# Capsule routing on eight cores: the item table laid out, loaded and waited for by score chunks, a new list of stages, and six merged semaphores

### What does this kernel compute?

```python
mask = (seq != 0)                      # seq: 512 users x 200 items of 12500
u = (emb_table[seq] @ s_w + s_b)       # per user, item and capsule (K = 4), 128 wide
capsule_b = 0
for _ in range(3):
    capsule_b = where(mask == 0, -10000, capsule_b)
    c = softmax(capsule_b over the capsules)
    v = squash(sum over the items of c * u)
    capsule_b += u . v
interest = v                           # 4 capsules of 128 per user
w = softmax(interest . emb_table[seq[:, -1]])
final = sum over the capsules of w * interest
score = final @ emb_table.T            # 512 x 12500
```

### What does the change do?

Four things change. The transposed table is laid out in DRAM and in SBUF by score chunk (for chunk j the four quarters' columns side by side), so that one chunk's columns are contiguous in each row. It is loaded in 7 transfers, one for each chunk (917,504 bytes for six of them), still behind the last gather, each with its own semaphore; the first score stage that uses a chunk waits for that chunk alone. The list of stages is new: among other moves, two score chunks of group 0 stand ahead of `routes:1.1` (three before), and the others stand in pairs between later stages of group 1. Three pairs of semaphores (six) that guarded two neighbouring VectorE instructions become three that count both, which takes three waits by themselves out of VectorE's loop.

```diff
--- before.py
+++ after.py
@@ -67,8 +67,6 @@

 CHUNK = 448

-TABLE_PIECES = 20
-EARLY_PIECES = 0
 ROWS_UNDER_WAY = 3


@@ -101,32 +99,32 @@


 ORDER_TEXT = """
-newest:0.0 masked_first:0.0 newest_copy:0.0 share_bias:0.0 split_low:0.0 turn:0.0 turn_copy_even:0.0 first:0.0
-turn_copy_odd:0.0 masked_first:1.0 share_bias:1.0 split_low:0.1 turn:0.1 turn_copy_even:0.1 first:0.1
...
-match_sum:0.2 high:1.1 mid:1.1 low:1.1 square:1.1 least:0.2 turn_back:1.1 spread_bias:1.1 log:1.1 one_plus:1.1
-back_copy:1.1 length:1.1 project:1.1 attention:0.2 denominator:1.1 inverse:1.1 factor:1.1 gain:0.2 spread_factor:1.1
-add_parts:1.1 masked_sum:1.1 final:0.2 scale:1.1 accumulate:1.1 final_copy:0.2 score:0.0 peak:1.1 shift:1.1 exp:1.1
-score:0.1 score_copy:0.0 total:1.1 invert:1.1 score:0.2 coefs:1.1 score_copy:0.1 coef_low:1.1 routes:1.1 shares:1.1
-score_copy:0.2 share_bias:1.2 sum:1.2 capsules:1.2 score:0.3 square:1.2 match:1.2 log:1.2 score:0.4 one_plus:1.2
-length:1.2 score_copy:0.3 denominator:1.2 inverse:1.2 factor:1.2 score:0.5 score_copy:0.4 attend:1.2 match_sum:1.2
-score_copy:0.5 score:0.6 least:1.2 attention:1.2 score_copy:0.6 gain:1.2 final:1.2 final_copy:1.2 score:1.0 score:1.1
-score_copy:1.0 score:1.2 score_copy:1.1 score:1.3 score_copy:1.2 score:1.4 score_copy:1.3 score:1.5 score_copy:1.4
-score:1.6 score_copy:1.5 score_copy:1.6
+newest:0.0 masked_first:0.0 newest_copy:0.0 split_low:0.0 share_bias:0.0 turn:0.0 first:0.0 turn_copy_even:0.0
+turn_copy_odd:0.0 split_low:0.1 turn:0.1 first:0.1 masked_first:1.0 turn_copy_even:0.1 turn_copy_odd:0.1 split_low:0.2
...
+mid:1.1 low:1.1 turn_back:1.1 spread_bias:1.1 square:1.1 log:1.1 back_copy:1.1 length:1.1 one_plus:1.1 least:0.2
+denominator:1.1 inverse:1.1 factor:1.1 project:1.1 spread_factor:1.1 attention:0.2 gain:0.2 add_parts:1.1 scale:1.1
+accumulate:1.1 peak:1.1 shift:1.1 final:0.2 masked_sum:1.1 final_copy:0.2 exp:1.1 total:1.1 invert:1.1 coefs:1.1
+coef_low:1.1 score:0.0 score:0.1 routes:1.1 score_copy:0.0 shares:1.1 score_copy:0.1 sum:1.2 share_bias:1.2
+capsules:1.2 score:0.2 score:0.3 square:1.2 log:1.2 length:1.2 score_copy:0.2 score_copy:0.3 match:1.2 one_plus:1.2
+denominator:1.2 inverse:1.2 factor:1.2 attend:1.2 match_sum:1.2 score:0.4 score:0.5 least:1.2 attention:1.2
+score_copy:0.4 gain:1.2 final:1.2 score:0.6 final_copy:1.2 score_copy:0.5 score_copy:0.6 score:1.0 score:1.1
+score_copy:1.0 score_copy:1.1 score:1.2 score:1.3 score_copy:1.2 score_copy:1.3 score:1.4 score:1.5 score_copy:1.4
+score_copy:1.5 score:1.6 score_copy:1.6
 """


@@ -148,7 +146,6 @@
     PART_SEQ = SEQ // LIST_PARTS
     QUARTER = ITEMS // K
     CHUNKS = -(-QUARTER // CHUNK)
-    PIECE = ITEMS // TABLE_PIECES
     ORDER = schedule()
     PAIRS = [[(BLOCK_START[j] + u) // PAIR for u in range(0, BLOCK_TILES[j], PAIR)] for j in range(BLOCKS)]
     GROUP_PAIRS = TILES // PAIR
@@ -313,7 +310,7 @@


         seq_landed, weights_landed, consts_landed = sem("seq_landed"), sem("weights_landed"), sem("consts_landed")
-        table_landed = sem("table_landed")
+        chunk_landed = sems("chunk_landed", CHUNKS)
         rows_landed = sems("rows_landed", ROWS_UNDER_WAY + 1)
         newest_landed = sem("newest_landed")
         ident16_ready = sem("ident16_ready")
@@ -349,11 +346,8 @@
         peak_ready = sems("peak_ready", GROUPS)
         factor_ps_ready = sems("factor_ps_ready", GROUPS)
         proj_mid_ready = sems("proj_mid_ready", GROUPS)
-        proj_rest_ready = sems("proj_rest_ready", GROUPS)
         spread_ready = sems("spread_ready", GROUPS)
         inverse_ready = sems("inverse_ready", GROUPS)
-        coef_high_ready = sems("coef_high_ready", GROUPS)
-        exp_weighted = sems("exp_weighted", GROUPS)
         proj_high_ready = sems("proj_high_ready", GROUPS)
         proj_low_ready = sems("proj_low_ready", GROUPS)
         projT_ps_ready = sems("projT_ps_ready", GROUPS)
@@ -402,6 +396,11 @@
         def chunk(j):
             return j * CHUNK, min(CHUNK, QUARTER - j * CHUNK)

+        def items_of(j, k):
+
+            at, size = chunk(j)
+            return slice(K * at + k * size, K * at + (k + 1) * size)
+
         def tiles_of(g, j):
             at = g * TILES + BLOCK_START[j]
             return slice(at, at + BLOCK_TILES[j])
@@ -449,11 +448,11 @@
                 sp.dma_start(seq[part * USERS:(part + 1) * USERS, :], seq_in[:, at:at + PART_SEQ]).then_inc(seq_landed, 16)

             sp.wait_ge(weights_landed, 32)
-            for i in range(TABLE_PIECES):
-                if i == EARLY_PIECES:
-                    wait_rows(sp, GROUPS * TILES)
-                sp.dma_start(tableT_sb[:, i * PIECE:(i + 1) * PIECE], tableT[:, i * PIECE:(i + 1) * PIECE]
-                             ).then_inc(table_landed, 16)
+            wait_rows(sp, GROUPS * TILES)
+            for j in range(CHUNKS):
+                at, size = chunk(j)
+                here = slice(K * at, K * (at + size))
+                sp.dma_start(tableT_sb[:, here], tableT[:, here]).then_inc(chunk_landed[j], 16)
             for n, (g, j) in enumerate(SCORES):

                 at, size = chunk(j)
@@ -711,16 +710,15 @@
                 elif stage == "mid":

                     nc.vector.tensor_tensor(proj_rest[g][:, :], proj_ps[g], proj_parts[g][:, 0, :], ALU.subtract
-                                            )._wait_ge(proj_high_ready[g], i + 1).then_inc(proj_rest_ready[g], 1)
+                                            )._wait_ge(proj_high_ready[g], i + 1).then_inc(proj_mid_ready[g], 1)
                     nc.vector.tensor_tensor(proj_parts[g][:, 1, :], proj_ps[g], proj_parts[g][:, 0, :], ALU.subtract
                                             ).then_inc(proj_mid_ready[g], 1)
                     nc.vector.scalar_tensor_tensor(products[g][:, :], caps_ps[g], 1.0, bias_rows, ALU.mult, ALU.mult,
                                                    accum_out=s["bias_dot"]).then_inc(bias_dot_ready[g], 1)
                 elif stage == "low":

-                    dve.wait_ge(proj_rest_ready[g], i + 1)
                     nc.vector.tensor_tensor(proj_parts[g][:, 2, :], proj_rest[g][:, :], proj_parts[g][:, 1, :], ALU.subtract
-                                            )._wait_ge(proj_mid_ready[g], i + 1).then_inc(proj_low_ready[g], 1)
+                                            )._wait_ge(proj_mid_ready[g], 2 * (i + 1)).then_inc(proj_low_ready[g], 1)
                 elif stage == "match":

                     dve.wait_ge(newest_ready, 1)
@@ -758,18 +756,16 @@
                 elif stage == "total":
                     nc.vector.reduce_sum(total[g][:, :], by_user(expd[g]), axis=AX)._wait_ge(expd_ready[g], i + 1).then_inc(spread_ready[g], 1)
                     nc.vector.tensor_tensor(by_user(exp_weights[g]), by_user(expd[g]), weight[:, g, :].unsqueeze(2).to_broadcast([P, GROUP_USERS, K]),
-                                            ALU.mult).then_inc(exp_weighted[g], 1)
+                                            ALU.mult).then_inc(inverse_ready[g], 1)
                 elif stage == "invert":
                     nc.vector.reciprocal(total[g][:, :], total[g][:, :])._wait_ge(spread_ready[g], i + 1).then_inc(inverse_ready[g], 1)
                 elif stage == "coefs":
-                    dve.wait_ge(exp_weighted[g], i + 1)
                     nc.vector.tensor_tensor(by_user(coef_parts[g][:, 0, :]), by_user(exp_weights[g]), over_k(total[g]), ALU.mult
-                                            )._wait_ge(inverse_ready[g], i + 1).then_inc(coef_high_ready[g], 1)
+                                            )._wait_ge(inverse_ready[g], 2 * (i + 1)).then_inc(coef_ready[g], 1)
                     nc.vector.tensor_tensor(by_user(coef[g]), by_user(exp_weights[g]), over_k(total[g]), ALU.mult).then_inc(coef_ready[g], 1)
                 elif stage == "coef_low":
-                    dve.wait_ge(coef_high_ready[g], i + 1)
                     nc.vector.tensor_tensor(coef_parts[g][:, 1, :], coef[g][:, :], coef_parts[g][:, 0, :], ALU.subtract
-                                            )._wait_ge(coef_ready[g], i + 1).then_inc(coef_parts_ready[g], 1)
+                                            )._wait_ge(coef_ready[g], 2 * (i + 1)).then_inc(coef_parts_ready[g], 1)
                 elif stage == "attend":

                     dve.wait_ge(factor_ready[g], STEPS)
@@ -1032,15 +1028,17 @@
                 elif stage == "score":
                     at, size = chunk(i)
                     scored = SCORES.index((g, i))
+                    if SCORES.index((g, i)) == min(SCORES.index((h, i)) for h in range(GROUPS)):
+
+                        pe.wait_ge(chunk_landed[i], 16)
                     if scored == 0:
-                        pe.wait_ge(table_landed, 16 * TABLE_PIECES)
                         for parity in range(2):
                             pe.wait_ge(turn_copied[parity], GROUPS * GROUP_PAIRS // 2)
                     elif i == 0:
                         pe.wait_ge(score_copied[scored % 2], scored // 2)
```

(41 more changed lines are left out.)

### Where does the old version spend its time?

One profiled execution on the slowest core, in us unless ns is written; L12 is line 12 of the kernel. 1 busy time (PEld: TensorE's weight loads), 2 busy tenths in 40 slices (PEclk: granted clock), 3 DMA queues, 4 the chain that ended last, 5 costly groups with the idle time before them and its releaser, 6 DMA issues.

```text
span 118.3 us, 2312 instructions; the slowest of 8 cores (115.7 to 118.3 us)
## 1 busy us (share of the span) xinstructions
PE 71.8 (61%) x866; PEld 46.0 (39%) x866; DVE 43.0 (36%) x173; ACT 27.4 (23%) x86; POOL 53.1 (45%) x71
## 2 busy tenths in 40 slices
PE   0004998632305657839885699597900799779800
PEld 0003487502305616635665678356700235232100
DVE  2385400402112144663706865845850003402400
ACT  4042133100101203020601341406000153712300
POOL 6092888899889888988999100000000000000000
PEclk9999999855555555555875555555555559977995
DMA  0160111011110111111011498999992032533790
GB/s 9 15 223 0 39 34 32 19 31 32 44 32 16 33 33 25 29 32 32 23 31 29 119 232 237 273 301 319 284 310 105 6 152 81 196 112 126 214 210 15
DMA packets 6419, 12.09 MB, mean 102 GB/s; under 512 B 1265, under 2 KB 3057, under 8 KB 6402
## 3 DMA queue, kind: packets, MB, share of 16 engines
q1 hardware_dynamic: 5056, 9.65, 27.2%
q0 software_dynamic: 1056, 1.57, 5.3%
q10 hardware_dynamic: 290, 0.65, 1.8%
HBM read 9.23 MB, written 3.20 MB: 105 GB/s over the span
## 4 chain that ended last, share of the span: by engine, by line
POOL 27%; DMA 21%; PE 14%; issue 14%; SPq 11%; DVE 5%; ACT 2%; POOLq 1%; DVEq 0%
POOL exact L488 20%; PE turned L878 12%; DMA tableT_sb<-in_tableT 11%; SPq L455 11%; DMA exact<-in_table,index 7%; POOL exact L493 7%; DMA seq<-in_seq 3%; PE sums_bank L878 2%; DVE top L654 1%; DVE keys L656 1%; ACT outst L588 1%; POOLq L488 1%; SPq L449 0%; DVE sums L708 0%; PE capsules_bank L878 0%
## 5 line engine op out<-in xcount | busy, mean ns | idle before, releaser
L488 POOL DMA_INDIRECT exact<-in_table,index x32 | 35.2, 1100 | 7.6 <-issue 5.3
L878 PE MATMUL turned<-tableT_sb,final 128*32 128x448 f32 (+1 forms) x112 | 15.6, 700 | 7.0 <-DMA tableT_sb<-in_tableT 6.7
L949 PE MATMUL turned<-ident,exact 128*128 128x128 bf16 x96 | 11.1, 295 | 12.2 <-DVE exact L697 12.2
L949 PEld LDWEIGHTS turned<-ident,exact 128*128 128x128 bf16 x96 | 8.7, 135 | 16.8 <-DVE exact L697 16.8
L697 DVE TENSOR_TENSOR exact<-exact 128x512 f32<-128x512 f32 (+1 forms) x10 | 5.8, 584 | 24.3 <-POOL exact L493 24.3
L493 POOL TENSOR_TENSOR exact<-exact 128x128 f32<-128x128 f32 x32 | 13.0, 409 | 1.3 <-DMA exact<-in_table,index 0.6
L545 ACT COPY partsT<-turned 128x384 f32<-128x384 f32 x8 | 3.8, 479 | 28.1 <-PE turned L949 28.1
L878 PEld LDWEIGHTS turned<-tableT_sb,final 128*32 128x32 f32 x112 | 3.6, 127 | 15.5 <-issue 10.2
L588 ACT COPY outst<-turned 128x448 f32<-128x448 f32 (+1 forms) x11 | 5.8, 530 | 15.9 <-PE turned L878 15.8
L878 PE MATMUL sums_bank<-coef_parts,exact 128*128 128x16 f16 x192 | 5.8, 174 | 3.2 <-DVE coef_parts L771 3.2
L878 PEld LDWEIGHTS sums_bank<-coef_parts,exact 128*128 128x128 bf16 x192 | 5.5, 104 | 5.2 <-DVE coef_parts L771 3.7
(11 more groups left out here) (125 smaller groups left out, 102.2 us busy)
## 6 DMA issues: line engine op xcount, KB each, us to landing
tableT_sb<-in_tableT SPq DMA_DIRECT2D x20, 312.5 KB, 9.3
scores<-outst SPq DMA_DIRECT2D x12, 224.0 KB, 3.4
exact<-in_table,index POOLq DMA_INDIRECT x32, 2.6
scores<-outst SPq DMA_DIRECT2D x2, 218.5 KB, 3.7
params<-in_params ACTq DMA_DIRECT2D x1, 322.0 KB
consts<-in_consts ACTq DMA_DIRECT2D x1, 306.0 KB, 3.0
seq<-in_seq SPq DMA_DIRECT2D x2, 25.0 KB, 2.6
row_params<-in_row_params ACTq DMA_DIRECT2D x1, 2.5 KB
```

The lines of the kernel that those rows point to most:

```text
L488: nc.gpsimd.indirect_dma_start(out=exact[:, n, 0, :], out_offset=None, in_=table, in_offset=bass.IndirectOffsetOnAxis(ap=index[:, g, t:t + ...
L878: return nc.tensor.matmul(out_, lhsT, rhs, start=start, stop=stop, skip_group_check=True)
L949: last = nc.tensor.transpose(dst[:, j * P:(j + 1) * P], part(g * TILES + pair * PAIR + j // X_PARTS, j % X_PARTS), ident16[:, :])
```

### What were the times without the change?

| | before |
|---|---|
| median of 3 runs | 119.4 us (119.2 to 136.65) |
| profiled execution, its own time | 119.93 us |
| span of the profiled core (slowest of 8) | 118.3 us |
| spans of the 8 cores | 115.7 to 118.3 us |
| TensorE busy | 71.8 us, 61% |
| GpSimd busy | 53.1 us, 45% |
| VectorE busy | 43.0 us, 36% |
| ScalarE busy | 27.4 us, 23% |
| DMA | 12.09 MB, mean 102 GB/s |

### Faster or slower?

The kernel now needs 3.5% less time.

| | before | after |
|---|---|---|
| median | 119.3 us (4 runs) | 115.17 us (4 runs, 114.76 to 115.59) |
| ratio to before | | 0.9654, 95% interval 0.9595 to 0.9713 |
| profiled execution, its own time | 119.93 us | 114.86 us |
| spans of the 8 cores in it | 115.7 to 118.3 us | 110.7 to 113.0 us |
| core with the longest span | core 3 | core 5 |

What follows compares the result with a forecast made beforehand. The prediction took the path to be bound by the whole table's landing at 91.96 us, which holds all scores and routes 1.1 behind them. Sum: 119.4 - 7.8 + 3.7 - 0.3 = 115.0 us, range 111.5 to 118.2.

Steps and rivals of the forecast that it cites:

- The first step: On core 3's path, group 1's sums of step 1 (routes 1.1) begin 7.8 us sooner, behind two early-landed score chunks.
- The second step: After the table wait, TensorE's lost rest keeps its clock low: 3.7 us given back, a bit over half of 6.6 us.
- the last seven chunks: Last score chunks on TensorE: at lasting half clock they take 11.0 instead of 7.4 us, another 3.6 us.
- pairs of score chunks at half clock: Group 0's pairs, 3.1 us each, outlast vector work of about 2.0 and 1.8 us, adding some 3 us with chunk 6.
- the 6.6 us that were forecast: Full loss if TensorE stays at half clock to the end; with 1.5 us stretch of group 1's first steps, 119.4 us.
- The third step: Before the scores start at 86 us, merged semaphores and the new order save 0.3 us.

### Why the prediction came out right, and which of its steps failed

**The main cause.** The kernel got 4.1 us faster (119.3 to 115.17 us, ratio 0.9654) because group 1's sums of step 1, which stand behind group 0's first score chunks in TensorE's order, no longer wait for the whole table. On core 3 they begin at 88.9 instead of 96.95 us. Two runs bear on it from two sides. With one wait for the whole table put back into the changed kernel, the ratio went from 0.9654 to 0.9876, 2.6 us slower, and TensorE stood 4.42 us for the table on core 0. With the old list of stages put back and the waits by chunk kept, the ratio was 0.9651, the whole gain. The waits by chunk alone, in the kernel before, were not run.

**The other parts.** The new list alone, in the kernel before, gave 1.0047 (1.0019 to 1.0075), a loss of 0.5%. The merged semaphores alone gave 1.0003 (0.995 to 1.0055). With each chunk's transfer split into four shorter ones the ratio was 0.9692 (0.9626 to 0.9758), not told apart from the change. One difference stays without a cause: the changed kernel with the wait for the whole table had 0.9876, though its list alone had 1.0047. These two differ in the length of the transfers, the layout and the semaphores. On cores 0 to 3 the sums of step 1 begin 0.8 us sooner with the seven long transfers (93.4 against 94.2 us on the mean), as the table lands sooner; about half of the missing 2.0 us lies elsewhere, between the last copy of scores and the end (6.8 against 7.8 us).

**The sum, redone on the profiles.** The change moves the start of group 1's sums of step 1; from there a core needs some time to its last copy of scores, and from the copy to its end, in which the last stores land. In us:

| | sums begin | to the last copy | to the end | span |
|---|---|---|---|---|
| slowest core before (core 3) | 96.95 | 15.6 | 5.8 | 118.3 |
| slowest core after (core 5) | 91.51 | 15.5 | 6.0 | 113.0 |
| mean of the cores before | 95.7 | 14.6 | 6.7 | 117.0 |
| mean of the cores after | 89.9 | 15.1 | 7.0 | 112.0 |

**The first step, 7.8 us gained on the path, was right on the core that it was read from, and too large as a term of the kernel's time.** Core 3 gained 8.1 us at that point, but core 3 was the one whose table landed last (91.96 us; 89.8 to 91.3 us on the others). On the mean of the cores the sums begin 5.8 us sooner, and between the slowest core before and the slowest after 5.4 us.

**The second step, 3.7 us given back by TensorE's clock, failed.** Between the two slowest cores it is nothing (15.6 and 15.5 us to the last copy), on the mean of the cores 0.5 us. The forecast held that the rest while the table was awaited had bought the clock's rise, and that half clock would last without it. The clock rose on core 3 between 94 and 95 us after, with TensorE busy in every microsecond from 85 to 94, and the last seven chunks ran at a clock of 0.95, against 0.77 before. With the old list of stages put back, again without a rest, cores 0 to 3 had full clock from the start of the sums to the last copy.

What was right is that pairs of score chunks at half clock outlast the vector work behind which they stand. But that cost 1.3 us (from the sums to group 1's final 8.5 us on core 3, 7.2 us on core 6, which had full clock), not 3, and the last seven chunks cost nothing: the way from the final to the last copy took 7.3 us on core 3, against 8.0 before. So half clock was paid before as well, at another place. All in all the way from the sums to the last copy took 14.0 us before at a mean clock of 0.97 to 1.00 and 15.6 us at 0.86, and after 14.2 us at 0.97 to 1.00 and 15.2 to 15.9 us at 0.78 to 0.83. No core ran it at half clock to the end, so the 6.6 us that were forecast for that were not put to the test.

The Trainium skill, in "TensorE: Matmul & The Clock Gate", section "Part 1: The HAM clock gate (the "warmup" mystery)", says: "the default state is throttled, and activity releases the throttle." By that sentence a rest buys nothing, and the rise amid work on core 3 agrees. How busy TensorE is doesn't tell by itself which core has the clock, though: from 36 to 60 us after, TensorE was busy for 18.0 us on core 2 and 17.9 us on core 3, at a granted clock of 1.00 and 0.50.

**The third step, 0.3 us saved before the scores start, was too small to be tested.** The merged semaphores alone gave no gain that could be seen, within 0.6 us. In the new order group 0's final, which lets the score chunks begin, came 0.6 us sooner on core 3 (85.28 against 85.85 us), and group 1's coefficients came 0.4 us later.

**That 115.0 us met 115.17 us is luck.** In the profiled pair the first term was 2.4 us too large and the second 3.7 us too large, with opposite signs. The rest lies in which executions were profiled: their own times differ by 5.1 us (119.93 and 114.86), the medians by 4.1.

**A late core, which a common wait can hide.** In each profile one or two cores run group 1's steps 1.3 to 4 us behind the others, because VectorE or ScalarE stands still for some microseconds around 47 to 62 us with a releaser that the profile can't name. Before, core 7 had such a wait of 2.40 us and its coefficients came at 88.98 us, but its first score chunk could start only at 90.2 us, when the table was there, and it ended 2.5 us ahead of the slowest core. With only the semaphores merged, also under the wait for the whole table, the core with the latest coefficients (91.31 us) ended first of all. After, the wait on core 7 is 3.23 us, a second one follows, the coefficients come at 91.82 us against 88.13 us on core 3, and cores 5 and 7 end last (113.0 and 112.6 us). But this costs less than it looks: a core that is late at its last copy (106.99 and 106.78 us, against 103.6 to 105.0 on the others) is at its end after 6.0 and 5.8 us, the others after 6.9 to 8.1 us, so that the next core ends at 112.3 us, only 0.7 us ahead of the slowest. On the mean over 4 executions after, the slowest core's span is 1.5 us above the median core's; over 18 before, 1.1 us. So the late cores take part of the gain, some tenths of a microsecond more than before; they don't account for the whole difference between 7.8 and 5.4 us.

**The stores of group 0.** With them left out the ratio was 0.9498, 1.6% below the change. The two profiled spans differ by only 0.4 us, and the stores of group 1 landed no faster, so the stores take a share whose place isn't found.

**What stays open.** What holds VectorE and ScalarE on the late cores wasn't tried: no run here takes it away. What sets the clock's level on each core isn't shown either, and neither is why the time from the last copy to the end differs between kernels (6.7 us on the mean before, 7.0 after, 7.9 with the new list alone).

### What carries over to other kernels?

A wait for a whole transfer is dear less for the work that needs it than for what stands behind that work in the engine's order: put waits by piece there first, and only then look at the order of stages and at the length of transfers. When a kernel's time is that of its slowest core, a gain read on one core is not the kernel's: list the same link on all cores before and after, from the link to the last copy and on to the end, since a common wait hides the spread of what comes before it, and the end can give back part of a lag. Don't charge a lost rest to the clock before the rows of several cores show the stretch at both levels.

### What was not expected of the hardware?

- A mean granted clock of 0.78 to 0.86 instead of 0.97 to 1.00 made the way from group 1's sums of step 1 to the last copy only 1.0 to 1.7 us longer, of 14 to 16 us. Much of it is waits between engines, and at full clock the last score chunks wait for the copies ahead of them (PSUM to SBUF 0.53 us on ScalarE, 0.62 us on VectorE, two banks).
- The clock rose from 0.50 to 1.00 between 94 and 95 us on core 3 with TensorE busy throughout, and cores with nearly the same busy time had it at different levels.
- VectorE waited 2.4 to 3.2 us ahead of the same instruction, 49 to 50 us into the run, on two of the eight cores: on 5 and 7 before, after, and in the runs with the old list, with the list alone and without group 0's stores, and on 1 and 3 in the runs with split transfers and with merged semaphores, which were measured on another chip than those three.
- Cores that came late to their last copy of scores were at their end sooner after it (5.8 to 6.0 us, against 6.9 to 8.1 us on the others, after).
